# Channel mix and x transforms as 64-row tiles, splits of two images at a time, and spectrum rows reordered

### Which function is being tuned?

```python
# L0_tok: B, S, C, L, M1, M2 = 64, 64, 32, 4, 12, 12 over all cores
h = conv1x1(concat([x, grid]), p_w, p_b)
for i in range(L):
    x_ft = rfft2(h, norm='ortho')
    lo = einsum("bixy,ioxy->boxy", x_ft[:, :, :M1, :M2], w_lo[i])
    hi = einsum("bixy,ioxy->boxy", x_ft[:, :, -M1:, :M2], w_hi[i])
    x1 = irfft2(out_ft(lo, hi), norm='ortho')
    x1 = relu(conv1x1(x1, w1_w[i], w1_b[i]))      # done on the spectrum here
    h = h + conv1x1(x1, w2_w[i], w2_b[i])
h = conv1x1(relu(conv1x1(h, q1_w, q1_b)), q2_w, q2_b)
```

### Which lines change?

The channel mix and the inverse x transform run as matmuls on 64 rows, two row groups that write different banks. The mix stores its result so that one image pair comes out on 128 partitions (two images of 64 rows), with two half-rows of ky in the two banks; the split then covers two images in one instruction, and the high and the low part are tensors of their own. The x transform becomes 24 matmuls (three products for each of two row halves and four pairs) instead of 16. The rows of the spectrum go from k-part-image to image-part-k or part-k order, with the constants permuted to match, so that the copies into `y_spectrum`, the block diagonal and the split move runs of elements. The banks t, u and g become double banks. One filler moves from ahead of the mix to behind it, and one from behind the transform; behind the mix are four instead of two.

```diff
...
 SLAB = K4 * 2 * B * KXI
 KSLAB = SLAB // K4
 ROW = O4 * KY
+J2, JP = 2, 2
+KY_ORDER = [J4 * g + J2 * p + j for p in range(JP) for g in range(KYG) for j in range(J2)]
+PAIRS = B // 2
 PADDED = 64
 LO = 64
 D, E, TILES = 64, 8, 4
...
 FWD = {"fwd_x_f": (128, 192), "ident": (128, 128)}
 LIFT = {"lift": (3 * KY, KYG * 128)}
 ROWS = {"dc_s": (1, KSLAB), "dc_y": (1, 128), "bias_rows": (1, 2 * L * C)}
-REST = {"w2_bd": (128, 3 * 128), "w1_bd": (128, L * 128), 
+REST = {"w2_bd": (128, 3 * 128), "w1_bd": (128, L * 64),
         "q1a": (33, 128), "p0": (33, 1), "p12": (33, 3), "bias_s": (32, 5), "grid_l": (3, 256), "grid_r": (3, S),
         "w2_c": (32, L * C), "q1_t": (32, MID), "odd_even": (32, 128), "own_pair": (32, OP), "eye": (128, Y32), "q2s": (128, 1), "q2b": (128, 1)}
-HALF = {"inv_x_h": (112, 128), "inv_x_l": (112, 128), "inv_y_h": (128, 256), "inv_y_l": (128, 256),
+HALF = {"inv_x_h": (128, 128), "inv_x_l": (128, 128), "inv_y_h": (128, 256), "inv_y_l": (128, 256),
         "fwd_y_h": (128, 48), "fwd_y_l": (128, 48), "fwd_x_h": (128, 192), "fwd_x_l": (128, 192)}
 W64 = {"wqk0": 128, "wqks0": 128, "wv0": 64, "gate_w0": E, "w1_0": E * 128, "wqk1": 128, "gate_w1": E, "w1_1": E * D}
 W64_AT = {n: sum(list(W64.values())[:k]) for k, n in enumerate(W64)}
...
         lo = (a - hi.astype(np.float64)).astype(np.float16)
         if name == "inv_x":
 
-            gap, zero = np.zeros((LO - ROW, 2 * S), np.float16), np.zeros((LO, 2 * S), np.float16)
-            hi, lo = np.concatenate([hi, gap, hi]), np.concatenate([lo, zero])
+            gap = np.zeros((LO - ROW, 2 * S), np.float16)
+            hi, lo = (np.concatenate([a, gap, a, gap]) for a in (hi, lo))
         out[name + "_h"], out[name + "_l"] = hi, lo
     return out
 
...
-    fwd_x = np.zeros((BH, S, 2, K4, 2, BH, KXI))
+    fwd_x = np.zeros((BH, S, 2, K4, BH, 2, KXI))
...
-    inv_x = np.zeros((KX3, KXP, K4, 2, 2, S))
+    inv_x = np.zeros((KX3, KXP, 2, K4, 2, S))
...
-            inv_y[:, o, :KY, 0, h, o] = (twice * cy)[:, y]
+            inv_y[:, o, :KY, 0, h, o] = (twice * cy)[KY_ORDER, y]
...
     t.q_sum = t.d[:].rearrange("p g n -> p (g n)")[:, 0:2 * COLS].rearrange("p (h n) -> p h n", h=2)
     t.p = sb("mode_products", [128, KYG, KX3, 256])
     t.y = sb("y_spectrum", [128, KYG, B, PADDED])
-    t.ys = sb("y_split", [128, B, C, KYP], f16)
+    t.ys = [sb(f"y_split_{i}", [128, PAIRS, C, KYP], f16) for i in "hl"]
     t.zeros = sb("zeros", [128, 1], f16)
     t.t1 = [sb(f"t1_{i}", [128, 2, 2, COLS], f16) for i in "hl"]
     t.r = [sb(f"r_{i}", [128, OG, 2, COLS], f16) for i in "hl"]
...
         sem = lambda n: ctx.enter_context(nc.semaphore(n))
         t = allocate(nc, ctx, d)
         c = t.c
-        T = ctx.enter_context(nc.psum_tensor("bank_t", [128, 2 * COLS], f32))
-        U0, U1, G0, G1, Q0, Q1 = (ctx.enter_context(nc.psum_tensor("bank_" + n, [128, COLS], f32)) for n in ("u0", "u1", "g0", "g1", "q0", "q1"))
-        T0, T1 = T[:, 0:COLS], T[:, COLS:2 * COLS]
-        LEFT, RIGHT = (T0, T1, U0[:]), (U1[:], G0[:], G1[:])
-        W1_BANKS = (T0, U1[:], T1, G0[:])
+        T, U, G = (ctx.enter_context(nc.psum_tensor("bank_" + n, [128, 2 * COLS], f32)) for n in "tug")
+        Q0, Q1 = (ctx.enter_context(nc.psum_tensor("bank_" + n, [128, COLS], f32)) for n in ("q0", "q1"))
+        (T0, T1), (U0, U1), (G0, G1) = ((x[:, 0:COLS], x[:, COLS:2 * COLS]) for x in (T, U, G))
+        LEFT, RIGHT = (T0, T1, U0), (U1, G0, G1)
         MIX = (RIGHT, LEFT, RIGHT)
-        TB, UB, GB, QB = (T0, T1), (U0, U1), (G0, G1), (Q0, Q1)
+        TB, UB, GB, QB = (T0, T1), (U0, U1), (G0, G1), (Q0[:], Q1[:])
         FULL = ((0, 1, 4, 6, 7), (0, 1, 2, 3))
-        HID_BANKS, Y_BANKS = (T0, T1, U0[:]), (U1, G0, G1, Q1)
+        HID_BANKS, Y_BANKS = (T0, T1, U0), (U1, G0, G1, Q1)
         UNITS = L * OG
         SUMS = 5
 
...
             else:
                 eng.wait_ge(p_dve, l * 4 + n // 2 + 1)
 
+        def w1_out(q):
+
+            return (T, U, G)[q % 3][:].rearrange("p (j n) -> p j n", j=JP)[:, :, 0:C * KY // JP].rearrange("p j (o n) -> p o j n", o=C)
+
         def u_banks(l, n):
 
             if n % 2 == 0:
...
                         last = tr((LEFT, RIGHT)[k][g][:, 128 * x3:128 * x3 + 128], t.p[:, g, x3, 128 * k:128 * k + 128], c["ident"])
                     last.then_inc(y_ps[k], 1)
 
-                def w1_mix(l, bp):
+                def w1_mix(l, q):
 
                     pe.wait_ge(y_sb, 2 * (l + 1) * KYG)
-                    o = W1_BANKS[bp][:, 0:C * KY].rearrange("p (o y) -> p o y", y=KY)
+                    if q == 3:
+
+                        pe.wait_ge(y_low, l * PAIRS + 1)
                     for g in range(KYG):
-                        last = mm(o[:, :, J4 * g:J4 * g + J4], t.y[:, g, 2 * bp:2 * bp + 2].rearrange("p b n -> p (b n)"), c["w1_bd"][:, 128 * l:128 * l + 128], start=True, stop=(g > 0))
-                        if g == 0:
-                            last = mm(o[:, :, 0], c["dc_y"], c["bias_rows"][:, C * (L + l):C * (L + l) + C], start=False, stop=True)
+                        for p in range(JP):
+                            own = slice(64 * p, 64 * p + 64)
+                            last = mm(w1_out(q)[:, :, p, J2 * g:J2 * g + J2], t.y[own, g, 2 * q:2 * q + 2].rearrange("p b n -> p (b n)"), c["w1_bd"][own, 64 * l:64 * l + 64],
+                                      start=True, stop=(g + p > 0))
+                            if g + p == 0:
+                                mm(w1_out(q)[:, :, 0, 0], c["dc_y"][0:64], c["bias_rows"][0:64, C * (L + l):C * (L + l) + C], start=False, stop=True)
                     last.then_inc(w1_ps, 1)
 
                 def t_product(l, p):
...
                     if p > 0:
 
                         pe.wait_ge(t_low, l * OG // 2 + p)
-                    for b in range(B):
-                        if p == 0 and b % 4 == 0:
-
-                            pe.wait_ge(y_low, l * B + b + 2)
-                        elif p == 0:
-                            pe.wait_ge(y_low, l * B + b + 1)
-                        for i in range(2):
-                            last = mm(T[:, 128 * b:128 * b + 128], t.ys[0:112, b, 8 * p:8 * p + 8].rearrange("p a n -> p (a n)"), c["inv_x_h" if i == 0 else "inv_x_l"], start=(i == 0), stop=(i == 1))
+                    else:
+                        pe.wait_ge(y_low, (l + 1) * PAIRS)
+                    for q in range(PAIRS):
+                        for step, (a, i) in enumerate(((0, "h"), (0, "l"), (1, "h"))):
+                            for h in range(2):
+                                half = slice(64 * h, 64 * h + 64)
+                                last = mm(TB[h][:, 128 * q:128 * q + 128], t.ys[a][half, q, 8 * p:8 * p + 8].rearrange("p a n -> p (a n)"), c["inv_x_" + i][half],
+                                          start=(step == 0), stop=(step == 2))
                     last.then_inc(t_ps, 1)
 
                 def u_product(l, n):
...
                     for k in range(2):
                         to_channels(l, 2, k)
                     if l > 0:
-                        fill(3)
+                        fill(2)
                     if l == 0:
                         head_weights()
                         keep_warm(WARM_SECOND)
-                    for bp in range(B // 2):
-                        w1_mix(l, bp)
+                    for q in range(PAIRS):
+                        w1_mix(l, q)
                     if l == 0:
                         head_spread()
-                    fill(2)
+                    fill(4)
                     if l == 0:
                         pe.wait_ge(ld_half, 16)
                     t_product(l, 0)
...
 
                         pe.wait_ge(ld_token, 16)
                         mm(G0[:, 0:D], c["wv1_l"], c["wo1"], start=True, stop=True).then_inc(wvo_ps, 1)
-                    fill(5)
+                    fill(4)
                     for n in range(OG):
                         u_product(l, n)
                         if n % 2 == 0 and n // 2 + 1 < OG // 2:
...
                     for g in range(KYG):
                         act.wait_ge(tr_ps, l * KYG + g + 1)
                         for k in (0, 1):
-                            A(placed(t, g, k), LEFT[g][C * k:C * k + C, 0:J4 * KSLAB].rearrange("p (j n) -> p j n", j=J4), cp).then_inc(bd_act, 1)
+                            A(placed(t, g, k), LEFT[g][C * k:C * k + C, 0:J4 * KSLAB].rearrange("p (j n x) -> p j n x", j=J4, x=KXI), cp).then_inc(bd_act, 1)
                     for n in range(0, GROUPS, 2):
                         act.wait_ge(mix_ps, l * GROUPS + n + 1)
                         A(t.p[:, n // KX3, n % KX3], MIX[n // KX3][n % KX3][:, 0:256], cp).then_inc(p_act, 1)
...
                         act.wait_ge(y_ps[0], l * KYG + g + 1)
                         if l == 0:
                             act.wait_ge(zeroed, 1)
```

(82 more changed lines are left out.)

### What does the profiler show before the change?

How to read it: one execution, slowest core, us unless ns; L and a number is a source line. 1 busy time by engine, 2 the same in 40 slices (tenths; PEclk the granted TensorE clock), 3 DMA queues, 4 the chain that set the end, 5 groups by cost and what they waited for, 6 DMA issues and landing times.

```text
span 283.6 us, 7260 instructions; the slowest of 8 cores (280.5 to 283.6 us)
## 1 busy us (share of the span) xinstructions
PE 268.4 (95%) x3118; PEld 181.6 (64%) x3118; DVE 167.1 (59%) x373; ACT 127.3 (45%) x241; POOL 111.3 (39%) x95
## 2 busy tenths in 40 slices
PE   8998999999999999999999989999999978999892
PEld 5798756667976465879746649797544345465451
DVE  6262758746347558372556673537376477787784
ACT  2053557733246668242648661445264441370240
POOL 5000089699200799200009999930000012173213
PEclk9997999999999999999999999999999999899998
DMA  6999800000370000000700000000000000000000
GB/s 135 302 248 365 290 4 2 3 2 0 92 246 0 2 2 2 2 2 0 290 7 1 3 2 3 2 0 2 2 0 2 0 0 2 0 3 0 0 2 18
DMA packets 3365, 14.50 MB, mean 51 GB/s; under 512 B 905, under 2 KB 1094, under 8 KB 3206
## 3 DMA queue, kind: packets, MB, share of 16 engines
q1 hardware_dynamic: 3248, 13.94, 15.9%
q10 hardware_dynamic: 86, 0.09, 0.2%
HBM read 13.91 MB, written 0.13 MB: 49 GB/s over the span
## 4 chain that ended last, share of the span: by engine, by line
PE 76%; DVE 13%; POOL 5%; ACT 3%; issue 2%; DVEq 0%; ACTq 0%; POOLq 0%
PE bank_q L638 14%; DVE y_split L1010 6%; PE bank_u L600 6%; PE bank_g L542 5%; PE bank_q L462 5%; PE bank_q L600 4%; PE bank_u L542 4%; PE bank_t L577 4%; PE bank_g L616 3%; PE bank_t L542 3%; PE bank_g L515 2%; PE bank_t L651 2%; PE bank_g L600 2%; DVE r_l L1028 2%; PE bank_u L515 2%
## 5 line engine op out<-in xcount | busy, mean ns | idle before, releaser
L344 POOL TENSOR_TENSOR q_full<-pack_rest,q_w_spread 128x2048 f32<-128x2048 f32 x4 | 14.8, 3710 | 85.8 <-PE bank_q L638 54.0
L1028 DVE SCALAR_TENSOR_TENSOR r_l<-bank_u,r_h 128x512 f16<-128x512 f32 x32 | 20.6, 685 | 22.7 <-ACT r_h L894 22.6
L412 POOL TENSOR_TENSOR s_block_diagonal<-s_block_diagonal,minus_half 128x2 f32<-128x2 f32 x8 | 5.5, 694 | 58.3 <-DVE s_block_diagonal L1076 58.3
L638 PE MATMUL bank_q<-r_h,q_h 64*128 64x512 f16 x128 | 25.8, 380 | 0.0
L638 PE MATMUL bank_q<-r_l,q_h 64*128 64x512 f16 x128 | 25.5, 376 | 0.0
L638 PE MATMUL bank_q<-r_h,q_l 64*128 64x512 f16 x128 | 25.5, 376 | 0.0
L462 PE MATMUL bank_q<-zeros 128*128 128x512 f16 x78 | 23.6, 431 | 0.9 <-DVE zeros L953 0.9
L894 ACT ACTIVATE r_h<-bank_u 128x512 f16<-128x512 f32 x32 | 17.4, 595 | 15.7 <-PE bank_u L600 15.7
L963 DVE TENSOR_TENSOR t_l<-bank_t,t_h 128x1024 f16<-128x1024 f32 x16 | 19.6, 1225 | 7.4 <-ACT t_h L851 5.7
L616 PEld LDWEIGHTS bank_g<-pack_half,r_h 128*128 128x128 f16 x384 | 16.1, 96 | 6.8 <-issue 3.8
L577 PEld LDWEIGHTS bank_t<-pack_half,y_split 112*128 112x128 f16 x256 | 14.4, 98 | 8.9 <-issue 6.4
(11 more groups left out here) (270 smaller groups left out, 611.6 us busy)
## 6 DMA issues: line engine op xcount, KB each, us to landing
mode_weights<-in_w_modes SPq DMA_DIRECT2D x12, 768.0 KB, 11.3
mode_weights<-in_split SPq DMA_DIRECT2D x1, 2024.0 KB, 9.6
pack_rest<-in_rest SPq DMA_DIRECT2D x1, 831.5 KB, 14.6
head_acc<-in_x_head SPq DMA_DIRECT2D x4, 128.0 KB, 13.4
pack_half<-in_half SPq DMA_DIRECT2D x1, 312.0 KB, 15.0
pack_token<-in_token SPq DMA_DIRECT2D x1, 298.0 KB, 19.5
pack_fwd<-in_fwd SPq DMA_DIRECT2D x1, 160.0 KB, 2.6
pack_first<-in_first SPq DMA_DIRECT2D x1, 134.0 KB, 2.7
```

The costliest lines, as they stand in the source:

```text
L638: last = mm(QB[h][:], t.q[b][half, l % 2, 2 * n + i].rearrange("p m y -> p (m y)"), t.r[a][half, n, i], start=(first and i == 0 and step = ...
L1028: V.scalar_tensor_tensor(t.r[1][:, n, h], u_banks(l, n)[h][:], 0.0, t.r[0][:, n, h], ALU.max, ALU.subtract).then_inc(r_low, 1)
```

### What were the times without the change?

| | |
|---|---|
| time, median of 3 runs | 284.74 us (284.64 to 284.91) |
| the profiled execution's own time | 285.5 us |
| its span, slowest core | 283.6 us (cores 280.5 to 283.6) |
| TensorE matmuls busy | 268.4 us, 95%, 3118 instructions |
| TensorE weight loads busy | 181.6 us, 64% |
| VectorE busy | 167.1 us, 59%, 373 instructions |
| ScalarE busy | 127.3 us, 45%, 241 instructions |
| GpSimd busy | 111.3 us, 39% |
| chain that ended last | PE 76%, DVE 13%, POOL 5%, ACT 3%, issue 2% |
| largest steps of the chain | PE L638 14%, DVE y_split L1010 6%, PE bank_u L600 6%, PE bank_g L542 5% |

### What happened to the run time?

The edit saved 2.3% of the run time.

| | before | after |
|---|---|---|
| time, median | 284.69 us (284.64 to 284.91, 4 runs) | 278.19 us (277.99 to 278.54, 4 runs) |
| spans by core in the profiled execution | 280.5 to 283.6 us | 273.1 to 276.2 us |

The ratio is 0.9771, 95% interval 0.9755 to 0.9788: 6.5 us faster.

What follows compares the result with a forecast made beforehand. TensorE's fixed queue in each layer was taken as the bound, its chain passing over VectorE's eight subtractions. Savings of 4.5 + 2.3 + 2.2 = 9.0 us gave 275.7, shaded to 276.8 us; range 274.0 to 280.5 us.

Steps and rivals of the forecast that it cites:

- The deduction of 1.1 us: Whole kernel: the summed 275.7 us was shaded to 276.8 us for weight loads and waits that pair badly.
- Layers 1 to 3, 1.5 us each forecast: TensorE's wait for the splits goes, less a mix wait and later y combination: 1.5 us a layer, 4.5 in all.
- about half of the mix: Channel mix in layers 1 to 3: about half its time goes, within the 1.5 us a layer.
- Layer 0, the full 2.3 us forecast: Layer 0, without such products to cover the queue: the halved splits are worth their full 2.3 us.
- The x transforms, 2.2 us forecast for nine of them: Three x transforms per layer in the TensorE-bound part, nine counted as layer 2 hides most: 2.2 us saved.
- The guess of 0.75 us for 24 matmuls in pairs: An x transform: 16 matmuls in 1.00 us become 24 of 64 rows, running in pairs, about 0.75 us.
- the same chain was expected to hide them: Layer 2: GpSimd's chain hides most of what the faster x transforms save, so nine count.
- Runs of six half-precision elements: Split instructions: such runs cost no more than before, since the copy writing runs of four takes 495 ns.
- the two costs that the forecast named: Layers 1 to 3: mix waits for first split before its fourth pair; y combination may end behind two fillers, not three.
- The strongest way to the other side: 64-row matmuls don't overlap: 24 take 1.5 us, mix 0.8 us more a layer, about 289 us; slower had chance 0.06.

### Why was the prediction right, and which of its terms missed?

The forecast was 276.8 us (274.0 to 280.5), faster; measured 278.19 us against 284.69. The direction held, and so did the mechanism in its outline: TensorE's path through each layer became shorter. Its sum before a deduction was 9.0 us; the stretches of one core give 6.27, and what they are made of differs from what was forecast. The deduction of 1.1 us, made for loads and waits that pair badly, brought the time nearer than the terms deserve.

**Main cause.** The 64-row tiles and the halved splits together shorten TensorE's path. With eight splits a layer put back into the changed kernel and the rest left as it is, the stretches of one core are 2.2 us longer over the four layers: in the changed kernel the halved splits carry 2.2 of the 6.3 us. The other 4.0 come with the rest of the change, most of them in places where TensorE waits for nobody. A kernel with only the fillers moved, and nothing else changed, took 284.64 us (ratio 1.0005), but its parts show what the tiles do. Layer 2 of core 0 in three kernels, in us; the times in the second to fourth row count from the first matmul of the mix:

| | before | only the fillers moved | changed kernel |
|---|---|---|---|
| fillers ahead of the mix, behind it, behind the x transform | 3, 2, 5 | 2, 4, 4 | 2, 4, 4 |
| first filler behind the mix | 3.77 | 3.77 | 3.35 |
| first matmul of the x transform | 5.17 | 6.47 | 5.94 |
| last subtraction of the splits ends | 6.38 | 6.37 | 4.81 |
| x transform to y transform | 4.83 | 3.69 | 3.52 |
| forward transform to the mix | 22.46 | 22.36 | 21.72 |

Between mix and y transform the second and third kernel wait for no other engine, so they differ there only by TensorE's own matmuls, which are 64-row tiles now: 0.53 us up to the x transform and 0.17 from there. The kernel before spends 4.83 - 0.65 (its fifth filler) - 3.69 = 0.49 us waiting for the last splits. Its last two x matmuls wait for VectorE (the idle time shown counts from the modelled end of the matmul ahead):

```profile
139.44 0.96 PE L577 MATMUL bank_t<-pack_half,y_split 112*128 112x128 f16 x14
140.71 0.29 PE L577 MATMUL bank_t<-pack_half,y_split 112*128 112x128 f16 x2 [0.31 <-DVE y_split L1010]
```

Ahead of the mix 22.46 - 0.65 (the filler that moved) - 21.72 = 0.09 us go, for a reason that stands below. The four parts make the 1.28 us of a layer. Moving the fillers alone saves the 0.49 too, but two fillers don't cover the strided combinations (the copies and additions that write the spectrum tile ahead of the mix), and the mix waits 22.36 + 0.65 - 22.46 = 0.55 us for them: the copies in runs are what lets the filler move. With the copies strided again in the changed kernel a layer's period was 54.06 us, against 53.32. The changed kernel with the old places of the fillers was not run; its last split would end 4.81 us after the mix began, and the x transform would be reached at 3.35 + 1.30 = 4.65, so the move should be worth about 0.2 us there, an estimate.

**Layers 1 to 3, 1.5 us each forecast, 1.28, 1.28 and 1.31 measured** (9.46 for 10.00 from mix to y transform and 21.72 for 22.46 ahead of it, in layer 1). The forecast put this down to the waits, half of the mix and a part of the x transform, without a size for each. The waits are 0.49 us, although the eight subtractions stood in the chain with 4.7: for most of that time TensorE had work of its own beneath them. The x transform gives 0.17. That the total comes so near is in part luck, since half of a mix of four times 0.89 us would be 1.8 us, and what the mix gave came from its ends.

**The step that failed: "about half of the mix".** The second and third pair of images took 0.90 and 0.89 us before and take 0.89 us now, though every matmul streams 64 columns instead of 128. In the kernel before, a pair needs eight loads of 128 float32 columns (a float32 matmul is two instructions: three matmuls and the bias). In the changed kernel the lower row group still needs eight, three matmuls and the bias again; the upper one works beside it. So the path would be eight loads long in both, 0.11 us apart; this count is read from the code, while the runs show what sets the pace. With the stationary columns halved a pair took 0.47 us, with the moving columns halved it stayed 0.89. The Trainium skill, "TensorE: Matmul & The Clock Gate", section "LDWEIGHTS (loading the stationary operand)", states of the loads: "A 32×128 weight load takes the same time as a 128×128 weight load", at columns/1.2 ns, which makes 107 ns for 128 columns as an estimate. The traces agree: 187 ns is the mean duration of a 64-row load, 191 ns that of the 128-row one, and eight loads at the estimated 107 ns make 0.86 of the 0.89 us.

What the mix did give, 0.42 us up to the first filler (3.77 to 3.35), came from its ends, where it meets the 64-row fillers, and the forecast had not thought of that. (The other 0.11 of the 0.53 us lies where those fillers meet the x transform.) The start of the mix in the kernel before, layer 2, core 0:

```profile
133.96 0.38 PE L638 MATMUL bank_q<-r_l,q_h 64*128 64x512 f16 x2
134.27 0.30 PEld L560 LDWEIGHTS bank_t<-pack_rest,y_spectrum 128*128 128x128 f32 x2 [0.42 <-DVE y_spectrum L1000]
134.27 0.49 PE L560 MATMUL bank_t<-pack_rest,y_spectrum 128*128 128x128 f32 x2
```

And in the changed kernel:

```profile
131.60 0.38 PE L649 MATMUL bank_q<-r_l,q_h 64*128 64x512 f16 x2
131.60 0.40 PEld L570 LDWEIGHTS bank_t<-pack_rest,y_spectrum 64*128 64x128 f32 x3
131.81 0.44 PE L570 MATMUL bank_t<-pack_rest,y_spectrum 64*128 64x64 f32 x4
```

The first 64-row load of the mix runs while the last filler streams, and the mix follows it by 0.21 us; the 128-row load starts only with its own matmul, 0.31 us behind the start of the last filler. The profile puts that idle time down to VectorE's combinations, but they ended 0.14 us earlier, and a mix that does wait for them starts 0.06 us after their end. The first pair then takes 0.84 us instead of 0.99, and behind the last pair the fillers come in 0.3 us sooner. Why the 128-row load doesn't start earlier was not tried.

**Layer 0, the full 2.3 us forecast, 0.79 measured** (mix to y transform, 8.44 to 7.65 us). The forecast took the halved queue of splits at its full size and forgot what lies beneath it, twice. The last subtraction ended 6.38 us after the mix began and ends at 4.91 now, 1.47 us earlier and not 2.3, as a pair of the mix (0.89 us) takes longer than a subtraction (0.56) and the splits now wait for it. And TensorE has work of its own there. Chain of the changed kernel in layer 0, on a core at full clock (core 7; start us, length us, what):

```profile
31.47 0.47 PE bank_t L570 x7
31.95 0.62 PE bank_q L500 x2
32.57 0.98 PE bank_q L468 x4
33.55 0.78 PE bank_t L587 x24
34.33 0.58 PE bank_q L507 x4
34.91 0.98 PE bank_q L468 x4
35.89 1.42 PE bank_u L611 x12
```

TensorE itself needs 5.3 us from the first mix matmul to the x transform, for a mix that hardly shrank here (3.71 us up to L500, 3.77 before), the spread of the head weights (L500) and four warm-up matmuls (L468), one more in all than before. The rest of the saving was lost behind that. With eight splits in the changed kernel this stretch took 8.82 us, 0.38 more than before, since there the x transform waits for all of them at once.

**The x transforms, 2.2 us forecast for nine of them, 1.3 measured.** The guess of 0.75 us for 24 matmuls in pairs was good: 0.78 us against 1.00. But the stretch between y and forward transform (in layer 3, up to the head's last product) became shorter by 0.43 us in layer 0, by 0.01 in layer 1, 0.29 in layer 2 and 0.88 in layer 3, and the 1.3 us are those of layers 0 and 3. Layer 1 had been counted as bound by TensorE, and there GpSimd ends last. Chain of the changed kernel in layer 1:

```profile
94.05 1.90 POOL q_h L353
95.94 0.07 issue
96.01 4.08 POOL q_l L355
100.09 0.46 POOL gs_h L360
...
100.62 1.00 POOL gs_l L362
```

ScalarE's copies wait for GpSimd's turn, so faster x transforms end in that wait. In layer 2 the same chain was expected to hide them, and did; the 0.29 us came between GpSimd's end and ScalarE's next relu (0.47 instead of 0.75 us). They go with the number of splits: with eight of them in the changed kernel, 64-row x transforms and all, this time is 0.75 us and the stretch 22.42 us again, as before. By which way was not settled.

**What held.** Runs of six half-precision elements cost VectorE nothing (558 ns for 556), and the number of partitions did not matter. Of the two costs that the forecast named, the mix's wait for the first split never showed in the chain, and the combinations did end in time behind two fillers, because they themselves had become faster: 349 ns instead of 480, and the copies ahead of them 488 instead of 868, with runs of four and eight float32 where single elements stood 256 bytes apart. The Trainium skill, "SBUF — State Buffer", section "Door 1: The DMA port swizzle (why `[64,N]` ≈ `[32,N]`)", has lines of 16 bytes, and a penalty for each access that goes to a new one; the direction agrees with these durations. With the strided walk put back the mix began 0.63 to 0.69 us later in a layer. The forecast had not counted this part at all. The strongest way to the other side, 64-row matmuls that take turns, was wrong: 24 of them take 0.78 us, not 1.5.

### What carries over to other kernels?

Before an engine's work is counted as saved because its rows or moving columns are halved, count the weight loads that stay on each row group: here a pair of images took 0.89 us with 128, 64 and 32 moving columns, and 0.47 only when the stationary columns were halved. Look at the ends of such a block too, where it meets products of another tile height: they gave 0.4 us here, its inside nothing. An engine that fills 4.7 us of the chain need not cost 4.7 us: take away the wait with a small experiment, or count the work beneath it, and here 0.5 remain. When a queue on another engine is halved, the saving ends where the work beneath it, in the waiting engine's own order, begins, so both are to be summed. Filler work placed ahead of a wait and the length of the queue that it covers belong together: moving fillers alone only moved the wait. And an experiment that puts an old part back into a new kernel must put its waits back as well: eight splits under an x transform that waits for all of them cost more than they did in the kernel before.

### What did the runs show of the hardware?

The granted clock of TensorE reacted to small changes. With the copies strided, or with half the moving columns in the mix at an unchanged pace, the clock fell on some cores, on core 3 below in the middle of layer 0's mix, and stayed at half, 1.2 GHz, through half of the layer, while others kept 2.4 GHz with the same instructions. Three stretches of core 2 in one execution of the kernel with strided copies (the columns are the stretch's length, the busy time of TensorE, its weight loads, VectorE, ScalarE and GpSimd, then the granted clock as a share of 2.4 GHz, and DMA):

```profile
31.00:36.00 5.00, 5.00 (x57) 2.47 (x58) 1.98 (x3) 1.55 (x4) 4.27 (x2) 1.00 0.37 136
36.00:44.00 8.00, 8.00 (x158) 4.82 (x154) 6.56 (x9) 6.69 (x12) 7.76 (x6) 1.00 0.01 2
44.00:60.00 16.00, 15.38 (x285) 10.48 (x280) 8.92 (x14) 8.77 (x18) 13.14 (x12) 1.00 0.01 3
```

The same stretches of core 3 in the same execution:

```profile
31.00:36.00 5.00, 5.00 (x29) 3.65 (x29) 1.67 (x3) 1.40 (x4) 0.38 (x1) 0.50 0.50 186
36.00:44.00 8.00, 8.00 (x53) 3.56 (x52) 1.42 (x2) 1.20 (x2) 7.86 (x3) 0.50 0.01 3
44.00:60.00 16.00, 16.00 (x168) 8.09 (x162) 7.60 (x10) 7.67 (x13) 5.90 (x7) 0.50 0.00 1
```

Core 3 came out at 294.0 us, core 2 at 277.2. With eight splits and only two of layer 0's warm-up matmuls behind the mix instead of four, every core's clock fell ahead of layer 0's y transform (from x to y transform 4.68 us on every core, against 2.34 on seven of the eight cores with eight splits and the new fillers), and the kernel took 295.2 to 301.8 us. On its core 4 TensorE was busy for only 2.71 of the 4.0 us from 30.0 to 34.0 (mean clock 0.76), and from 34.0 to 38.0 the clock was 0.50. The changed kernel itself has a milder case, core 4 in layer 0 (mean clock 0.57 from 32 to 36 us). Why some cores fell and others did not was not tried.
